# The first stage's causal mask for JC: a TensorE product replaced by a VectorE add in the bank

## Chip, core and metric

One core of one Trainium2 chip. The metric is the device time of one execution in microseconds, median over runs. All data are fp32 except where bf16 or the rounded form fp32r is named.

## What is computed

A decoder layer of three blocks on x of shape (4, 256, 256), each behind a norm and added to x: a 16-head causal self-attention with heads of 16, a block of 4 experts chosen by token id, and a block with its own 16-head attention (heads of 128) and a mixture of 16 experts, 4 for each token. The change lies in the first attention:

```python
def split_heads(x):
    return x.reshape(B, T, N_HEAD, hs).transpose(0, 2, 1, 3)
q = split_heads(idx @ Wq + bq)
k = split_heads(idx @ Wk + bk)
v = split_heads(idx @ Wv + bv)
scores = jnp.einsum('bhqd,bhkd->bhqk', q, k) * scale
causal = jnp.tril(jnp.ones((T, T), dtype=bool))
scores = jnp.where(causal, scores, -jnp.inf)
attn = jax.nn.softmax(scores, axis=-1)
out = jnp.einsum('bhqk,bhkd->bhqd', attn, v)
```

with B = 4, T = 256, N_HEAD = 16, hs = 16.

## The kernel before

The five engines run programs of their own that are written out by hand and meet at semaphores; each engine takes its instructions in order. There are eight PSUM banks of 512 fp32 columns.

**The first attention** is worked in 16 rounds n, each for one sample, one half of the channels and one half of that half's heads: four heads at a time. The queries are cut in two blocks of 128. A round has three jobs (`class Job`), each with a score bank of its own: JA and JB take the late queries of two heads each against all 256 keys, and JC takes the early queries of all four heads against the first 128 keys. Each fills one bank, 512 columns.

For each job, TensorE makes the scores (`pe_s1`, L490) and adds the causal mask to them by one more product, of a bf16 identity and the tile `trib` of zeros and -1e30 (L493): 256 columns for JA and JB, 512 for JC. VectorE takes the row maxima from the bank (`dve_max1`, L610), ScalarE the exponentials with their sums, one per head (`act_exp1`, L618), VectorE the reciprocals (L623), GpSimd multiplies (`pool_norm1`, L628), TensorE transposes the probabilities into a bank (`pe_t1`, L507), and a copy takes them out: ScalarE for JA (L636), VectorE for JB and JC (L644). When the three are out, TensorE multiplies by the values (`pe_pv1`, L523). VectorE takes that result out with its bias once in two rounds (`dve_o1`, L650).

**The order**, by the functions `pe_job`, `dve_job`, `act_job` and `pool_job`, which every engine calls for k = 0, 1, 2, ... with n = k // 3 and the jobs in turn:
- TensorE: JA's scores of n, JA's transposes of n-1, the products with the values of n-2; JB's scores, JB's transposes of n-1, the fill work of n (`F_JOBS`: projections L431 or L442 for later samples, the output projection L450, or transposes L457; rounds 8, 9, 11 and 12 have none); JC's scores, JC's transposes of n-1.
- VectorE: maximum of JA, reciprocal of JC of n-1, a part of the norm (L661, L665 or L677) in some rounds; maximum of JB, reciprocal of JA, copy of JB of n-1, L650 in some; maximum of JC, reciprocal of JB, copy of JC of n-1, an addition to x (L656) or a remainder (L220) in some.
- ScalarE: exponentials of JA, copy of JA of n-1; exponentials of JB, in rounds 6 to 12 the rounding of a weight (L750, L1055, L1061); exponentials of JC, L544, L546 or L604 in some.
- GpSimd: product of JC of n-1, then L554 and L556 in some rounds; of JA; remainders of weights (L760, L1070, L1065) in rounds 6 to 12 and L682 in rounds 0 to 3; of JB.

A job's score bank is written again once its exponentials are done. SyncE loads the stacked queries and keys of samples 2 and 3 (L579) when the jobs' score signals have come to the count of the sample that lay there before.

The expert stage follows (`pe_experts`, L228; `dve_experts` with L911, L939, L945), then the third block. 

Of the kernel before, what the change touches and what calls it, by code (L numbers as in the profile page):

```python
# [13 lines left out]
ALU = mybir.AluOpType  # L14
# [3 lines left out]
P = 128  # L18
# [11 lines left out]
HQ = HC // QUADS  # L30
# [35 lines left out]
def decoder_kernel(nc, x_in, tok_in, ctxT_in, wqT_in, wkT_in, wvT_in, woT_in, vec_in, bo_in, ffn_qk_in, ffn_v_in, ffn_o_in,  # L66
                   gate_in, sh_in, gu_in, wd_in, ln2_in, cst_in, ident_in, tri_in, out):
    with ExitStack() as ctx:
# [3 lines left out]
        def sem(name):  # L72
            return ctx.enter_context(nc.semaphore(name))
# [4 lines left out]
        def tmp(name, shape, dt=F32):  # L78
            return shared.enter_context(nc.sbuf_tensor(name, shape, dt))
# [30 lines left out]
        def early(name, shape, dt=F32):  # L110
            return prep.enter_context(nc.sbuf_tensor(name, shape, dt))
# [12 lines left out]
        trib = early("trib", [P, HQ, P], BF16)  # L124
        identb = early("identb", [P, P], BF16)
# [194 lines left out]
        qk1 = [tmp(f"qk1_{i}", [P, 1 + QUADS, HQ * CH, T], F32R) for i in range(2)]  # L320
# [17 lines left out]
        s_v1 = sem("s_v1")  # L338
        s_ve1 = sem("s_ve1")
        s_pv1 = sem("s_pv1")  # L340
        s_oe1 = sem("s_oe1")
        s_wo1 = sem("s_wo1")
        s_x1 = sem("s_x1")
# [30 lines left out]
        JA, JB, JC = Job("ja", (0, 1), True, 0), Job("jb", (2, 3), True, 1), Job("jc", (0, 1, 2, 3), False, 2)  # L374
        JOBS = (JA, JB, JC)

        def quad(n):
            return n // 4, n // 2 % 2, n % 2
# [102 lines left out]
        def pe_s1(pe, n, job):  # L481
            b, c, g = quad(n)
            load, times = stack_home(b, c)
            pe.wait_ge(s_qs[load], 96 * times)
            pe.wait_ge(s_ks[load][g], 48 * times)
            if n:
                pe.wait_ge(job.ex, len(job.heads) * n)
            rows = slice(P, 2 * P) if job.late else slice(0, P)
            for k, i in enumerate(job.heads):
                pe.matmul(job.scores()[:, k, :], qk1[b % 2][:, 0, c * HQ + i, rows],  # L490
                          qk1[b % 2][:, 1 + g, c * HQ + i, 0:job.keys], start=(k == 0), stop=False,
                          skip_group_check=True)
            pe.matmul(job.scores()[:, :, job.keys - P:job.keys], identb[:, :], trib[:, 0:len(job.heads), :],  # L493
                      start=False, stop=True, skip_group_check=True).then_inc(job.s, 1)

        def pe_t1(pe, n, job):
            pe.wait_ge(job.pn, n + 1)
# [29 lines left out]
        def pe_job(pe, k):  # L527

            n, job = k // 3, JOBS[k % 3]
            if n < NQ:  # L530
                pe_s1(pe, n, job)
            if k >= 3:
                pe_t1(pe, n - 1, job)
            if job is JA and n >= 2:
                pe_pv1(pe, n - 2)
            if job is JB and n < NQ:
                pe_fill1(pe, n)
# [27 lines left out]
        def stack_home(b, c):  # L565

            return ((c, 1), (2, 1), (0, 2), (2, 2))[b]
# [39 lines left out]

        def dve_max1(dve, n, job):
            dve.wait_ge(job.s, n + 1)
            dve.tensor_reduce(nmax1[:, n % 2, job.stats], job.scores(), AX.X, ALU.max, negate=True).then_inc(job.nm, 1)  # L610

        def act_exp1(act, n, job):
# [90 lines left out]
        def dve_job(dve, k):  # L703

            n, job = k // 3, JOBS[k % 3]
            if n < NQ:
                dve_max1(dve, n, job)
            if 1 <= k <= 3 * NQ:
                dve_recip1(dve, (k - 1) // 3, JOBS[(k - 1) % 3])
            if k >= 3 and job is not JA:  # L710
                dve_e1(dve, n - 1, job)
            dve_aux1(dve, k)
# [1513 lines left out]
```

## Time and profile before

| what | value |
|---|---|
| median of 3 runs | 668.37 us (667.96 to 669.76) |
| the profiled execution's own time | 669.59 us |
| its span | 667.8 us |
| mean granted TensorE clock | 0.977 |
| TensorE, VectorE, ScalarE, GpSimd busy | 615.2, 417.9, 352.5, 311.5 us |
| first mask product to last of the rounds (L493) | starts 25.1 to 113.1 us |

The span counts from the first to the last record of the profiled execution; its own time has what lies around it. Times in the rows are microseconds from the span's start. A matmul's end is modelled, and neighbouring durations overlap: how far one instruction pushes the next is read from the distance of two starts. Some matmul records are missing (40 of 48 of L493 are there, of JC's 8 of 16); a wait for a missing one shows as "remote".

### The profile page before, as it was taken

What the parts mean: (1) busy time and instruction counts of PE and PEld (TensorE: products, weight loads), DVE (VectorE), ACT (ScalarE), POOL (GpSimd) and SP (SyncE); (2) the same over time, 40 slices, a digit from 0 to 9 for tenths busy, and PEclk for the clock granted to TensorE, in tenths of its full rate; (3) what the DMA queues carried; (4) which work ended last, traced back from release to release, by engine and by line L of the source; (5) the groups of instructions that cost most, each with busy time, mean ns of one, the idle gap of its engine ahead of it and who ended that gap; (6) DMA issues with size and microseconds to landing.
All of it is one profiled execution on the core that took longest, in us unless ns stands there. A gap on an engine that the chain in (4) does not pass through costs nothing.

```text
span 667.8 us, 13445 instructions
## 1 busy us (share of the span) xinstructions
PE 615.2 (92%) x4135; PEld 537.6 (81%) x4145; DVE 417.9 (63%) x1087; ACT 352.5 (53%) x1120; POOL 311.5 (47%) x397
## 2 busy tenths in 40 slices
PE   7789888999889999999999999998997898887997
PEld 5668667899679999999999999987896787766874
DVE  5685887878556666666666666675895562332424
ACT  2567878443566565665657565664621443332320
POOL 7888887002743333333243433352016675666540
PEclk9799999999999999999999999998998987997999
DMA  5998920210000102020202020224805322223218
GB/s 173 221 133 214 159 35 1 81 68 2 1 1 2 64 0 63 0 63 0 63 0 63 0 63 0 81 89 96 221 23 159 116 87 79 88 84 90 72 67 312
DMA packets 27985, 52.36 MB, mean 78 GB/s; under 512 B 4235, under 2 KB 16011, under 8 KB 27851
## 3 DMA queue, kind: packets, MB, share of 16 engines
q1 hardware_dynamic: 22371, 38.79, 22.3%
q0 software_dynamic: 4512, 12.33, 5.8%
q10 hardware_dynamic: 1056, 0.66, 0.6%
q8 instruction: 25, 0.41, 0.3%
q14 instruction: 21, 0.17, 0.1%
HBM read 39.31 MB, written 12.45 MB: 78 GB/s over the span
## 4 chain that ended last, share of the span: by engine, by line
PE 64%; DVE 11%; issue 6%; ACT 5%; another core or an unknown queue 5%; POOL 4%; DMA 3%; SPq 1%; ACTq 0%; DVEq 0%; POOLq 0%
PE bank L228 41%; PE bank L1669 5%; PE bank L1142 2%; PE bank L1659 2%; DMA hx<-yb 2%; PE bank L507 2%; POOL p L628 2%; PE bank L1227 2%; PE bank L1133 1%; PE bank L1640 1%; PE bank L523 1%; DMA x<-in 1%; DVE k3l L1112 1%; PE bank L1597 1%
## 5 line engine op out<-in xcount | busy, mean ns | idle before, releaser
L281 POOL TENSOR_TENSOR p_sb<-p_sb,prec 128x256 f32<-128x256 f32 (+1 forms) x128 | 62.3, 508 | 172.3 <-DVE prec L275 172.3
L268 ACT ACTIVATE p_sb<-bank,nmax 128x256 f32<-128x256 f32 x64 | 30.4, 475 | 76.4 <-DVE nmax L261 76.4
L1884 DVE COPY hx<-bank 88x256 f32<-88x256 f32 x47 | 19.8, 420 | 74.6 <-PE bank L1659 35.0
L618 ACT ACTIVATE p<-bank,nmax 128x256 f32<-128x256 f32 (+1 forms) x128 | 52.6, 425 | 20.2 <-DVE nmax L610 19.6
L1484 POOL DMA_INDIRECT yb<-hx,dst x47 | 47.5, 1010 | 23.2 <-issue 11.7
L628 POOL TENSOR_TENSOR p<-p,rec 128x512 f32<-128x512 f32 x48 | 50.1, 1053 | 16.6 <-DVE rec L623 16.3
L228 PE MATMUL bank<-hTh,w3h 128*128 128x512 f32 x128 | 53.0, 414 | 1.8 <-DVE hTl L222 1.8
L228 PE MATMUL bank<-G,xTh 128*128 x188 | 52.6, 363 | 0.0
L1669 PE MATMUL bank<-wd,hx 88*128 x188 | 52.4, 405 | 0.0
L228 PE MATMUL bank<-hTh,w3l 128*128 128x512 f32 x128 | 50.4, 394 | 0.0
L228 PE MATMUL bank<-hTl,w3h 128*128 128x512 f32 x128 | 50.0, 391 | 0.0
L275 DVE RECIPROCAL prec<-psum_ 128x2 f32<-128x2 f32 x64 | 10.6, 166 | 62.7 <-ACT p_sb L270 62.7
L1479 POOL DMA_INDIRECT xg<-x2d,tok x24 | 23.5, 981 | 49.5 <-DVE sums L1857 31.7
L610 DVE TENSOR_REDUCE nmax<-bank 128x2 f32<-128x512 f32 (+1 forms) x48 | 32.7, 682 | 13.3 <-PE bank L493 7.5
L1537 ACT ACTIVATE hx<-bank 128x256 f32<-128x256 f32 x47 | 18.2, 387 | 42.6 <-PE bank L1669 25.0
L1531 ACT ACTIVATE hx<-bank 128x176 f32<-128x176 f32 x47 | 14.9, 318 | 46.9 <-PE bank L228 27.4
L228 PE MATMUL bank<-wv3h,hTh 128*128 128x256 f32 x128 | 37.1, 290 | 2.0 <-DVE q3l L1107 0.7
L1659 PE MATMUL bank<-ident,hx 128*88 128x128 f32 x94 | 19.5, 292 | 20.1 <-DVE hx L1878 15.9
L228 PE MATMUL bank<-wo3h,ctxTh 128*128 128x256 f32 x128 | 38.0, 297 | 0.0
L1669 PEld LDWEIGHTS bank<-wd,hx 88*128 88x128 f32 x188 | 34.3, 203 | 3.8
L1149 ACT ACTIVATE pt3h<-bank 128x256 fp32r<-128x256 f32 x64 | 25.2, 394 | 22.6 <-PE bank L1142 22.1
L507 PE MATMUL bank<-ident,p 128*128 128x128 f32 x192 | 30.6, 283 | 6.7 <-POOL p L628 5.8
(263 smaller groups left out, 2137.8 us busy)
## 6 DMA issues: line engine op xcount, KB each, us to landing
Gf<-in SPq DMA_DIRECT2D x16, 352.0 KB, 4.8
qk<-staged SPq DMA_DIRECT2D x36, 128.0 KB, 6.6
staged<-qk SPq DMA_DIRECT2D x8, 512.0 KB, 9.0
w<-in SPq DMA_DIRECT2D x16, 256.0 KB, 3.5
wd<-in SPq DMA_DIRECT2D x1, 2816.0 KB
wv<-in SPq DMA_DIRECT2D x9, 256.0 KB, 3.7
wo<-in SPq DMA_DIRECT2D x9, 256.0 KB, 2.8
hx<-yb SPq DMA_DIRECT2D x2, 1024.0 KB, 10.2
```

What stands on the lines that cost most here:

```text
L228: mm = pe.matmul(out, lhs[a], rhs[b], start=(start and i == 0), stop=(stop and i == 2), skip_group_check=check)
L268: act.activation(p_sb[:, k, 0:256], S_PS[k][:, 0:256], ACT.Exp, bias=nmax[:, k, 0:1], accum_out=sums[0]).then_inc(u.ex, 1)
L281: pool.tensor_tensor(p, p, r.to_broadcast(p.shape), ALU.mult).then_inc(u.pn, 1)
L507: mm = pe.transpose(ps[:, (k * job.keys // P + kb) * P:(k * job.keys // P + kb + 1) * P], job.probs(n % 2)[:, k, kb * P:(kb + 1) * P], ide ...
L610: dve.tensor_reduce(nmax1[:, n % 2, job.stats], job.scores(), AX.X, ALU.max, negate=True).then_inc(job.nm, 1)
L618: act.activation(job.probs(n % 2)[:, k, :], job.scores()[:, k, :], ACT.Exp, bias=nmax1[:, n % 2, i:i + 1], accum_out=sums1[:, n % 2, i:i + ...
L628: pool.tensor_tensor(p, p, rec1[:, n % 2, job.stats].unsqueeze(2).to_broadcast(p.shape), ALU.mult)\
L1149: act.activation(pt3[0][:, k, :], PT_PS[k][:, 0:256], ACT.Copy).then_inc(s_ph3, 1)
L1479: pool.indirect_dma_start(RG[s % RING], None, x2d[:, :], bass.IndirectOffsetOnAxis(ap=tok[:, s:s + 1], axis=0))\
L1484: pool.indirect_dma_start(yb[:, :], bass.IndirectOffsetOnAxis(ap=dst[:, s:s + 1], axis=0), ysb[:, s % 4, :], None)\
L1659: mm = pe.transpose(AT_PS[s % 2][0:DC, c * P:(c + 1) * P], amx[:, s % 2, c * DC:(c + 1) * DC], ident[:, :])
L1669: mm = pe.matmul(YS_PS[s % 2][:, 0:D], aT[:, s % 2, c, :], wd[:, bass.ds(e, 1), c, :].rearrange("p a n -> p (a n)"), start=(c == 0), stop= ...
```

## The change

JC's mask product is left out; its last score product carries the signal. VectorE, before JC's maximum, adds `trib` (128 x 4 x 128, bf16) to the score bank in place, and the maximum waits for that through a semaphore. JA and JB stay as they are.

```diff
+        s_mask = sem("s_mask")
...
             for k, i in enumerate(job.heads):
-                pe.matmul(job.scores()[:, k, :], qk1[b % 2][:, 0, c * HQ + i, rows],
-                          qk1[b % 2][:, 1 + g, c * HQ + i, 0:job.keys], start=(k == 0), stop=False,
-                          skip_group_check=True)
-            pe.matmul(job.scores()[:, :, job.keys - P:job.keys], identb[:, :], trib[:, 0:len(job.heads), :],
-                      start=False, stop=True, skip_group_check=True).then_inc(job.s, 1)
+                mm = pe.matmul(job.scores()[:, k, :], qk1[b % 2][:, 0, c * HQ + i, rows],
+                               qk1[b % 2][:, 1 + g, c * HQ + i, 0:job.keys], start=(k == 0),
+                               stop=(job is JC and k == HQ - 1), skip_group_check=True)
+            if job is not JC:
+                mm = pe.matmul(job.scores()[:, :, job.keys - P:job.keys], identb[:, :], trib[:, 0:len(job.heads), :],
+                               start=False, stop=True, skip_group_check=True)
+            mm.then_inc(job.s, 1)
...
         def dve_max1(dve, n, job):
             dve.wait_ge(job.s, n + 1)
+            if job is JC:
+                dve.tensor_tensor(job.scores(), job.scores(), trib[:, :, :], ALU.add).then_inc(s_mask, 1)
+                dve.wait_ge(s_mask, n + 1)
             dve.tensor_reduce(nmax1[:, n % 2, job.stats], job.scores(), AX.X, ALU.max, negate=True).then_inc(job.nm, 1)
```

## Rows read from the trace of the kernel before

**Rows 1.** The page, busy time, share of the span and instructions of each engine:
```profile
PE 615.2 (92%) x4135; PEld 537.6 (81%) x4145; DVE 417.9 (63%) x1087; ACT 352.5 (53%) x1120; POOL 311.5 (47%) x397
```
**Rows 2.** Windows: stretch, length, busy time of each engine, granted clock, DMA share, GB/s:
```profile
55.70:115.50 59.80, 51.76 (x469) 41.81 (x475) 47.84 (x115) 49.63 (x203) 48.49 (x51) 1.00 0.50 79
116.30:160.00 43.70, 43.70 (x288) 38.72 (x285) 36.25 (x71) 19.38 (x34) 4.56 (x7) 1.00 0.18 58
```
**Rows 3.** Waits of TensorE, 50 to 116 us: total, times, longest:
```profile
PE bank L523 <- issue: 2.9, 6, 0.6
PE bank L507 <- POOL p L628: 2.8, 6, 0.9
PE bank L523 <- DVE pt L644: 2.0, 6, 0.4
```
**Rows 4.** Timeline of TensorE around round 7's JC: start, duration, instruction, [idle before]:
```profile
70.72 0.75 PE L490 MATMUL bank<-qk 128*128 128x128 f32 x4
71.31 0.39 PE L493 MATMUL bank<-trib,identb 128*128 128x512 bf16 x1
71.54 0.60 PE L507 MATMUL bank<-ident,p 128*128 128x128 f32 x4
...
72.34 0.60 PE L507 MATMUL bank<-ident,p 128*128 128x128 f32 x4
73.38 0.86 PE L523 MATMUL bank<-pt,vb 128*32 128x256 f32 x16 [0.44 <-issue]
```
**Rows 5.** Timeline of VectorE, the same stretch:
```profile
71.74 0.69 DVE L610 TENSOR_REDUCE nmax<-bank 128x4 f32<-128x512 f32 x1 [0.89 <-PE bank L493]
...
72.42 0.67 DVE L644 COPY pt<-bank 128x512 f32<-128x512 f32 x1
```
**Rows 6.** Groups by line and form, VectorE, 50 to 113 us:
```profile
L610 DVE TENSOR_REDUCE nmax<-bank 128x4 f32<-128x512 f32 x11 | 7.5, 685 | 7.1 <-remote 5.5 <-PE bank L493 1.7
```
**Rows 7.** Timeline of VectorE and TensorE around round 11's JC:
```profile
92.63 0.68 DVE L610 TENSOR_REDUCE nmax<-bank 128x4 f32<-128x512 f32 x1
...
93.30 0.67 DVE L644 COPY pt<-bank 128x512 f32<-128x512 f32 x1
...
94.18 0.86 PE L523 MATMUL bank<-pt,vb 128*32 128x256 f32 x16 [0.62 <-issue]
```
**Rows 8.** Timeline of GpSimd, rounds 8 and 9:
```profile
79.02 3.04 POOL L628 TENSOR_TENSOR p<-p,rec 128x512 f32<-128x512 f32 x3
```
**Rows 9.** Timeline of TensorE, round 9, JB's transposes:
```profile
80.11 0.66 PE L507 MATMUL bank<-ident,p 128*128 128x128 f32 x4 [0.40 <-POOL p L628]
```
**Rows 10.** Timeline of VectorE, round 9, JB's copy:
```profile
80.81 0.69 DVE L644 COPY pt<-bank 128x512 f32<-128x512 f32 x1 [0.29 <-PE bank L507]
```
**Rows 11.** Timeline of TensorE, JA's transposes in rounds 3 and 4:
```profile
42.22 0.66 PE L507 MATMUL bank<-ident,p 128*128 128x128 f32 x4 [1.25 <-POOL p L628]
...
49.24 0.66 PE L507 MATMUL bank<-ident,p 128*128 128x128 f32 x4 [1.42 <-POOL p L628]
```
**Rows 12.** Timeline of VectorE, JC's copies in rounds 2 and 3:
```profile
40.90 0.67 DVE L644 COPY pt<-bank 128x512 f32<-128x512 f32 x1
...
47.74 0.67 DVE L644 COPY pt<-bank 128x512 f32<-128x512 f32 x1
```
**Rows 13.** Timeline of GpSimd, JB's product of round 1:
```profile
35.21 1.04 POOL L628 TENSOR_TENSOR p<-p,rec 128x512 f32<-128x512 f32 x1 [2.30 <-DVE rec L623]
```
**Rows 14.** Timeline of VectorE, head of the expert stage:
```profile
119.03 0.68 DVE L939 TENSOR_TENSOR zs<-zs,bank 128x512 f32<-128x512 f32 x1
119.74 0.69 DVE L945 TENSOR_TENSOR gu<-zs,onehot 128x512 f32<-128x512 f32 x1
120.35 0.68 DVE L644 COPY pt<-bank 128x512 f32<-128x512 f32 x1
```
**Rows 15.** Timeline of VectorE, round 12, the norm's two instructions:
```profile
94.98 2.23 DVE L677 TENSOR_SCALAR h<-x,mv,rstd 128x256 f32<-128x256 f32 x2
```
**Rows 16.** Windows, a stretch of the third block, columns as in rows 2:
```profile
608.00:612.00 4.00, 3.99 (x13) 3.51 (x14) 1.30 (x4) 0.99 (x4) 2.52 (x3) 0.50 0.27 70
```

## The prediction

> **What bounds the kernel now.** I began with the busy times. TensorE is busy for 92% of the span, VectorE for 63% [rows 1], which speaks for moving work from the first to the second. But that is a mean over stages. By stages [rows 2], TensorE is busy without a gap from 116.3 us on, in the expert stage, while in the attention rounds, where the change lies, it is busy for 51.8 us of 59.8 and VectorE for 47.8: no engine is full, so a chain across engines sets the pace. The waits name it. Between 50 and 116 us TensorE waited twelve times for the products of L523 (4.9 us: six put down to VectorE's copy L644, six to "issue") and six times, 2.8 us, with the transposes for GpSimd's product [rows 3].
>
> The order written out in the kernel explains those twelve. In round n (n = 0 to 15) VectorE takes the maximum of JC, the reciprocal of JB, then copies JC's transposes of round n-1 out of the bank (`dve_job`). TensorE's products L523, at the head of round n+1, need that copy. Round 7 shows it. TensorE starts JC's scores at 70.72 and the mask product at 71.31, for 0.39 us, so it ends at 71.70 [rows 4]. VectorE, idle for 0.89 us, starts the maximum at 71.74 and, behind a reciprocal, the copy at 72.42, to 73.09 [rows 5]. TensorE has done its last transposes at 72.94, waits 0.44 us, and starts L523 at 73.38, 0.29 us after the copy's end. L523 and the next round's JB scores, fill work and JC scores follow. So one loop runs through the maximum of JC once a round, and TensorE waits in it, not VectorE.
>
> **The mask product removed.** The next TensorE work starts 0.23 us after the mask product's start [rows 4], and 16 of them are 3.7 us of TensorE time. The last score product ends at 71.47 (70.72 + 0.75), against 71.70 for the mask: JC's signal comes 0.23 us earlier. The mask's weight load goes too; it lay beside other work.
>
> **The add put in.** It is a two-input 128x512 operation with one input in a bank. The nearest row is L939, 0.68 us; L945, which waits for L939's result, starts 0.71 us after it, while the copy behind L945, which doesn't, starts 0.61 after L945 [rows 14]. The new maximum waits for the add in the way L945 waits for L939: 0.71 us later than the add's start. What no row shows is VectorE writing into a bank. From below: all 128x512 rows I read lie at 0.67 to 0.69 us whatever the operation, so less than 0.6 is excluded. From above: the slowest two-step of VectorE here, L677 beside GpSimd work, took 2.23 us for two, 1.12 each [rows 15]. I take 0.71, the like-shaped row. The Trainium skill ("VectorE: DVE Perf Modes", the DRAIN section) says that a semaphore after each VectorE operation costs nothing extra against one at the end. By that rule the add would cost 0.61 like the copy behind L945, and the sum below would be 6.0 in place of 7.3; the two distances of [rows 14] speak against it.
>
> Queued behind the add and its wait on VectorE are the maximum of JC (for which ScalarE's four exponentials wait), the reciprocal of JB (GpSimd), the copy of JC (TensorE's L523) and all later VectorE work.
>
> **The sum, round by round.** In a round where VectorE waits for JC's scores, the step costs 0.71 - 0.23 = 0.48 us. In one where it comes to JC's maximum late, the earlier signal gives nothing: 0.71. Eleven maxima of JC lie between 50 and 113 us, with 7.1 us of idle time before them [rows 6]; going down VectorE's timeline, that idle time belongs to rounds 4, 5, 6, 7, 10 and 14, those with long fill work. In rounds 8, 9, 11, 12 and 13 there is none, nor in round 15, just behind that window; in round 11 the maximum starts at 92.63 with no wait before it, the copy at 93.30 and L523 at 94.18 [rows 7].
> - Rounds 4 to 7: 4 x 0.48 = 1.92. Rounds 10 and 14: 0.96.
> - Rounds 9, 11, 12, 13, 15: 5 x 0.71 = 3.55. The chain before the add starts at L523 (its JB scores, their maximum) or runs down VectorE without a gap, so nothing absorbs it.
> - Round 8: GpSimd had three products back to back from 79.02 [rows 8], and TensorE waited 0.40 us for them, to 80.11 [rows 9], and VectorE for TensorE 0.29 us, to 80.81 [rows 10]. This path (JB's exponentials, ctxT's rounding and remainder) passes round 8's add by. It hides 0.40: 0.31 is left.
> - Rounds 0 to 3: in round 0 the projections for sample 2 still lie between JC and the next use. At the head of rounds 3 and 4 TensorE waited 1.25 us (to 42.22) and 1.42 us (to 49.24) for GpSimd [rows 11], and GpSimd ran nearly unbroken from JB's product of round 1 at 35.21 [rows 13]. That product follows round 1's maximum of JC: 0.48. JC's copies of those rounds ended at 41.57 and 48.41 [rows 12]; with the 0.29 us of round 7 L523 could have gone at 41.86 and 48.70, but the transposes in front of it ended at 42.88 and 49.90: 1.0 and 1.2 us of slack. The two adds of rounds 2 and 3, 0.48 and 0.71, are 1.19 and fit in, all but some 0.1. Together 0.6.
>
> Sum: 1.92 + 0.96 + 3.55 + 0.31 + 0.6 = 7.3 us later at the head of the expert stage. From there TensorE is busy throughout [rows 2], and all stages behind start from its results, so the whole delay reaches the end. The profiled execution took 669.59 us with a span of 667.8; it would become 676.9. The median of the runs is 668.37, 1.2 below that execution, so I put the same sum on it: 675.7 us. No DMA is moved; SyncE's waits on the jobs' signals before the loads of samples 2 and 3 are met no later than VectorE's own work.
>
> **Rivals.**
> - *Faster: TensorE's work is what counts.* Place: every JC round. If the add fell into VectorE's idle time, 16 x 0.23 = 3.7 us would go: 664.7. It decides where L523 has slack of 0.48 us or more behind the copy. For it: 7.1 us of idle time before JC's maxima [rows 6]. Against: that idle time is a wait for JC's scores, not slack after them, and TensorE waits for L523 in all twelve rounds [rows 3]. 5%.
> - *No change.* The chain goes around JC as in round 8 in nearly all rounds, over GpSimd, which TensorE waited for 2.8 us in six waits [rows 3]. About 0.1 a round: +1 us, 669.4. 5%.
> - *Half hidden.* Only the rounds without idle time pay, 3.9 us, or only those with it, 2.9; what GpSimd and ScalarE have queued hides the rest. +3.5: 671.9. 12%.
> - *The maximum follows the add at the plain distance*, 0.61 as the copy behind L945 [rows 14], in the 13 rounds that pay (1 and 4 to 15): 13 x 0.10 = 1.3 less, 674.4. 12%. This is what the sentence of the Trainium skill above would give.
> - *Writing the bank is dear.* At 1.12 in place of 0.71, 13 x 0.41 = 5.3 more: 681.0. For: no row shows it. Against: all operations that read a bank cost the same. 10%.
> - *The clock falls.* TensorE's share in the rounds sinks from 87% to 51.8 - 2.3 of 59.8 + 6, 75%. In the third block there is a stretch, 608 to 612 us, with a granted clock of 0.50, that is 1.2 GHz [rows 16]; one such stretch costs 2 us, two of them 4: some 680. Against: it stood at 1.00 from 55.7 to 115.5 [rows 2], with no TensorE wait over 0.9 us [rows 3]. 5%.
> - *The forecast*: 51%.
>
> The removed product is really gone from TensorE and replaced in the one job named, so a change that does nothing isn't among them.
>
> **The numbers.** The likeliest case gives 675.7. The range leaves out both the faster and the no-change case (10%) and the dear bank (10%), and takes in the others: 671.2 to 679.8. A measurement of this kernel tells 0.3%, 2 us, from no change. Faster by more: 0.05. Within: 0.06. Slower by more: 0.89.
>
> **What would show it.** Right: 16 adds of about 0.68 us, the maximum 0.71 after each; in the rounds with long fill work the add starts 0.04 us after JC's last score product; L523's wait grows in place of vanishing, and TensorE's busy time falls by 4 to 6 us (16 x 0.23 by distance, 16 x 0.39 by duration) while the expert stage begins at about 123.6 in place of 116.3; L523 still starts 0.2 to 0.3 us behind the copy. The stages after it keep their lengths. Wrong: the transposes waiting for GpSimd take L523's place (half hidden), an add over 0.9 us, the maximum 0.60 behind it, a granted clock under 1.00 between 60 and 120 us, or the expert stage starting at 116 or before.

## The result, and the profile after

The changed kernel took 676.94 us (median of 10 runs, 671.92 to 683.43) against 668.2 us (666.47 to 671.16) before. The medians lie 8.7 us apart; the ratio, which leaves out the one execution in the slow state (683.43), is 1.0116, or 7.75 us, with a 95% interval from 1.0084 to 1.0149, or 5.6 to 10 us more. The profiled execution took 676.63 us with a span of 674.8, 7.0 over the span before.

Busy times of the profile after, the line of [rows 1]:

```profile
PE 615.2 (91%) x4127; PEld 537.2 (80%) x4129; DVE 428.4 (63%) x1103; ACT 352.7 (52%) x1120; POOL 312.3 (46%) x397
```

VectorE has 10.5 us more, near 16 adds of 0.7. TensorE shows the same 615.2 us. The windows below answer to [rows 2]; the first goes from round 5's L523 (now L526) to round 16's:

```profile
58.10:125.10 67.00, 51.57 (x463) 41.29 (x463) 55.27 (x126) 49.86 (x203) 48.88 (x51) 0.97 0.42 64
125.90:169.60 43.70, 43.70 (x288) 38.73 (x285) 36.36 (x71) 19.50 (x34) 4.56 (x7) 1.00 0.17 57
```

The eleven rounds take 67.0 us in place of 59.8, with nearly the same TensorE busy time and 7.4 us more of VectorE's. The expert stage takes 43.7 us as before, on a later start. The waits of TensorE, 52 to 126 us, answer to [rows 3]:

```profile
PE bank L526 <- issue: 7.1, 6, 1.5
PE bank L526 <- DVE pt L650: 6.2, 6, 1.2
PE bank L510 <- POOL p L634: 2.6, 6, 0.9
```

The wait in front of the products with the values went from 4.9 to 13.3 us. Round 7, TensorE's timeline, for [rows 4]:

```profile
73.97 0.74 PE L491 MATMUL bank<-qk 128*128 128x128 f32 x4
74.55 0.62 PE L510 MATMUL bank<-ident,p 128*128 128x128 f32 x4
...
75.38 0.60 PE L510 MATMUL bank<-ident,p 128*128 128x128 f32 x4
77.05 0.86 PE L526 MATMUL bank<-pt,vb 128*32 128x256 f32 x16 [1.07 <-issue]
```

and VectorE's, for [rows 5]:

```profile
74.75 0.70 DVE L614 TENSOR_TENSOR bank<-bank,trib 128x512 f32<-128x512 f32 x1 [0.51 <-PE bank L491]
75.49 0.69 DVE L616 TENSOR_REDUCE nmax<-bank 128x4 f32<-128x512 f32 x1
...
76.17 0.67 DVE L650 COPY pt<-bank 128x512 f32<-128x512 f32 x1
```

JC's scores end at 74.71 and the add starts 0.04 us later; the maximum starts 0.74 us after the add, the copy 0.68 after that, and ends at 76.84; L526 starts 0.21 us behind it. TensorE is done at 75.98 and waits 1.07 us, not 0.44. Round 11 has no VectorE wait in front of the add, as it had none before [rows 7]:

```profile
99.14 0.69 DVE L614 TENSOR_TENSOR bank<-bank,trib 128x512 f32<-128x512 f32 x1
99.87 0.69 DVE L616 TENSOR_REDUCE nmax<-bank 128x4 f32<-128x512 f32 x1
...
100.55 0.67 DVE L650 COPY pt<-bank 128x512 f32<-128x512 f32 x1
...
101.42 0.86 PE L526 MATMUL bank<-pt,vb 128*32 128x256 f32 x16 [1.34 <-issue]
```

The 16 adds are alike, by the view of the source line:

```profile
L614 DVE TENSOR_TENSOR bank<-bank,trib x16: 678/696/700, 28.0 to 122.9; 128x512 f32<-128x512 f32 x16
```

So an add that writes into the bank takes as long, to 0.01 us, as L939, which reads a bank and writes the tile `zs` (677/689/689 ns before). The Trainium skill ("VectorE: DVE Perf Modes", the TRN2 errata section) gives 691 ns for an fp32 tensor_tensor of 512 elements. The adds' median of 696 lies within 1% of it, though they have a bank on both sides and a bf16 second input.

The starts of the products with the values mark the rounds. The distance from the start at the head of round n to the next holds the add of round n. In us, from the two timelines of TensorE:

| round | before | after | more | predicted |
|---|---|---|---|---|
| 2, 3 | 6.84, 7.02 | 6.83, 7.03 | 0.00 | 0.1 |
| 4, 5, 6 | 5.86, 5.80, 5.85 | 6.35, 6.31, 6.35 | 0.49, 0.51, 0.50 | 0.48 each |
| 7 | 6.04 | 6.31 | 0.27 | 0.48 |
| 8, 9 | 4.92, 5.06 | 5.73, 6.59 | 0.81, 1.53 | 0.31, 0.71 |
| 10 | 5.84 | 6.43 | 0.59 | 0.48 |
| 11, 12, 13 | 4.98, 5.81, 4.69 | 5.62, 6.27, 5.39 | 0.64, 0.46, 0.70 | 0.71 each |
| 14, 15 | 5.85, 4.97 | 6.36, 5.70 | 0.51, 0.73 | 0.48, 0.71 |

Round 9 stands out. TensorE's timeline and a window show why:

```profile
82.78 1.51 PE L526 MATMUL bank<-pt,vb 128*32 128x256 f32 x16 [1.00 <-DVE pt L650]
```

```profile
82.80:86.00 3.20, 3.20 (x25) 2.31 (x26) 1.22 (x4) 2.01 (x9) 2.00 (x3) 0.52 1.14 139
```

The granted clock is 0.52 there, near 1.2 GHz, behind a wait of 1.00 us, and the sixteen products take 1.51 us, not 0.86. In e8 below, where the clock stays at 1.00, round 9 takes 5.40: the fall cost 1.19 us, the add 0.34. (Round 9's add costs so little because a wait of 0.40 us for GpSimd went with it.) The adds of rounds 2 to 15 then come to 6.55 us, and with round 1 (from the end of JC's score products to L523 or L526, 1.87 us before, 2.37 after: 0.50) to 7.05.

The expert stage starts at 125.93 in place of 116.29, 9.64 us later: 7.05 of the adds, 1.19 of that fall, 0.27 that JA's first scores were late and 1.13 by which JC's scores of round 1 slipped further, under a clock that stayed low for longer. The same 2 us of both kernels, before and after:

```profile
32.00:34.00 2.00, 2.00 (x12) 1.75 (x11) 2.00 (x3) 0.31 (x2) 0.91 (x1) 0.88 0.34 123
32.00:34.00 2.00, 2.00 (x6) 1.55 (x6) 2.00 (x4) 1.26 (x5) 2.00 (x2) 0.50 0.46 182
```

Whether the change made the start late or the clock low there isn't shown. By the end of the third block's attention (TensorE's products of zeros, 461.75 and 469.82) the difference is 8.07, at the end of the span 7.0. The first step of that is again the clock, in the kernel before:

```profile
450.00:456.00 6.00, 4.67 (x25) 4.46 (x26) 3.08 (x9) 2.06 (x7) 2.08 (x3) 0.72 0.00 0
```

The same stretch of the changed kernel (449.6 to 461 us) has 1.00.

### The profile page after: what moved, and what is told of

It reads as the page before. It is cut to its first block, busy times and chain, and to the rows that moved or that the text cites. A ratio compares the mean times of both kernels' runs of the same rounds, so it can differ in the third digit from the quotient of the medians.

```text
span 674.8 us, 13437 instructions
## 1 busy us (share of the span) xinstructions
PE 615.2 (91%) x4127; PEld 537.2 (80%) x4129; DVE 428.4 (63%) x1103; ACT 352.7 (52%) x1120; POOL 312.3 (46%) x397
## 4 chain that ended last, share of the span: by engine, by line
PE 66%; DVE 11%; issue 6%; ACT 5%; POOL 5%; DMA 3%; another core or an unknown queue 3%; SPq 1%; ACTq 0%; DVEq 0%; POOLq 0%
PE bank L228 42%; PE bank L1675 6%; PE bank L1148 2%; POOL p L634 2%; DMA hx<-yb 2%; PE bank L1665 2%; PE bank L1603 2%; PE bank L510 2%; PE bank L1233 1%; PE bank L1646 1%; PE bank L1139 1%; PE bank L491 1%; PE bank L526 1%; DMA x<-in 1%
```

## The experiments

All ratios are to the kernel before, with their 95% intervals.

**Product and add apart.** e1 takes the product away and puts nothing in:

```diff
             dve.wait_ge(job.s, n + 1)
-            if job is JC:
-                dve.tensor_tensor(job.scores(), job.scores(), trib[:, :, :], ALU.add).then_inc(s_mask, 1)
-                dve.wait_ge(s_mask, n + 1)
```

(against the changed kernel).

> JC's mask product is taken away and no add put in: JC's early queries see keys they should not, so this part of the mask is left out. Theory (the loop runs through JC's maximum and the copy to L523): only the rounds in which VectorE waits for JC's scores gain, 1, 4 to 7, 10 and 14, 0.23 us each: 1.6 us less than before, ratio 0.998. Rival (TensorE's work counts): 16 x 0.23 = 3.7 us less, 0.9945. Rival (JC is not on the chain): no change.

Measured: 1.0003 (0.9974 to 1.0032). The gain of 3.7 us, 0.9945, lies outside. By the timeline the distances of rounds 4 to 7, 10 and 14 shrank by 0.17, 0.22, 0.22, 0.08, 0.14 and 0.23 us; the rounds without a VectorE wait changed by less than 0.1, and the expert stage started at 115.24, 1.05 us earlier, two thirds of the 1.6 expected. Part of the rest went to GpSimd: TensorE's waits for its product rose from 2.8 to 3.4 us. Both that and no change lie in the interval of the time; the trace tells them apart. VectorE still waits 0.89 us in round 7, and its maximum starts 0.57 us sooner than in the kernel before:

```profile
71.17 0.69 DVE L613 TENSOR_REDUCE nmax<-bank 128x4 f32<-128x512 f32 x1 [0.89 <-PE bank L491]
```

e2 keeps the product and puts the add in too (against the kernel before):

```diff
+        s_mask = sem("s_mask")
...
             dve.wait_ge(job.s, n + 1)
+            if job is JC:
+                dve.tensor_tensor(job.scores(), job.scores(), trib[:, :, :], ALU.add).then_inc(s_mask, 1)
+                dve.wait_ge(s_mask, n + 1)
```

> VectorE's add is put in and TensorE's product stays (the mask is added twice, which gives the same probabilities). Theory: 0.71 us in rounds 1, 4 to 7, 9 to 15, that is 12 x 0.71 = 8.5, plus 0.3 for round 8 and some 0.3 for rounds 2 and 3: 9.1 us more than before, ratio 1.0136, and 1.5 to 2 us above the changed kernel. Rival (the loss comes from TensorE being less busy and its clock falling, the add itself being hidden): at most 1 to 2 us more than before, since TensorE keeps its work.

Measured: 1.0175 (1.0129 to 1.0221), 679.06 us, or 11.7 us more; the 9.1 expected lies just inside the interval. Rounds 4 to 7 are 0.73, 0.74, 0.74 and 0.49 longer than before, rounds 10 and 14 0.82 and 0.74: about 0.23 more than in the changed kernel, as JC's signal comes no earlier here. Rounds 8, 9 (by e8), 11, 12 and 15 are as in the changed kernel. Two rounds stand out. Round 13 is 2.15 longer, under a granted clock of 0.54 and 0.61 from 108 to 112 us. Round 3 is 0.92 longer, and GpSimd, which ran unbroken there, waits for JC's reciprocal:

```profile
47.38 1.04 POOL L632 TENSOR_TENSOR p<-p,rec 128x512 f32<-128x512 f32 x1 [1.31 <-DVE rec L627]
```

The slack of rounds 2 and 3, 1.2 us by the prediction, would be overdrawn by 0.2 only (2 x 0.71). What else was late stands in front of that reciprocal on VectorE, two instructions on the experts' `onehot` tiles, in e2 and in the changed kernel:

```profile
43.44 3.18 DVE L909 TENSOR_TENSOR onehot<-onehot 128x1024 bf16<-128x1024 bf16 x2
43.88 2.18 DVE L911 TENSOR_TENSOR onehot<-onehot 128x1024 bf16<-128x1024 bf16 x2
```

The same pair took 1.00 us longer in e2. Over all thirteen traces it takes 2.17 to 3.18 us.

TensorE kept all its work and the time rose further, so the lost TensorE work doesn't make the loss; the rounds that stand at a clock of 1.00 put it on the add.

**The rounds apart.** e3 and e4 make the change in some rounds only:

```diff
+ADD_IN = (8, 9, 11, 12, 13, 15)
...
-                               stop=(job is JC and k == HQ - 1), skip_group_check=True)
-            if job is not JC:
+                               stop=(job is JC and n in ADD_IN and k == HQ - 1), skip_group_check=True)
+            if job is not JC or n not in ADD_IN:
...
-            if job is JC:
+            if job is JC and n in ADD_IN:
```

(against the changed kernel; e4 has `(0, 1, 2, 3, 4, 5, 6, 7, 10, 14)`).

> The change in rounds 8, 9, 11, 12, 13 and 15 alone, where VectorE comes to JC's maximum without a wait. Theory: 5 x 0.71 + 0.31 = 3.9 us more than before, ratio 1.0058. Rival (VectorE has idle time in every round that takes the add): none.

> The change in the other ten rounds, 0 to 7, 10 and 14, where VectorE mostly waits for JC's scores. Theory: 6 x 0.48 + 0.6 = 3.5 us more than before, ratio 1.0052; with the lower clock of the first rounds up to 4.5. Rival (the idle time before JC's maximum hides the add): less than before by up to 10 x 0.23 = 2.3 us.

Measured: 1.0061 (1.0033 to 1.0089) and 1.0071 (1.004 to 1.0101), that is 4.1 and 4.7 us against 3.9 and 3.5 to 4.5 expected; neither "none" nor a gain is possible. In e3, rounds 8, 11, 12 and 15 are 0.81, 0.65, 0.46 and 0.73 longer, rounds 4 to 6 not at all. Rounds 9 and 13 are 1.52 and 1.87 longer, each with a clock fall like round 9's in the changed kernel (down to 0.50 in 80 to 82 and 104 to 106 us), 1.18 and 1.17 us beyond the 0.34 and 0.70 of the add. In e4, rounds 4 to 7, 10 and 14 are 0.49, 0.51, 0.51, 0.26, 0.60 and 0.50 longer, and the others within 0.1. Each round carries its own add.

**VectorE's order.** e5 (on the kernel before) and e6 (on the changed one) copy first. The edit of e5; in e6 the add stands where JC's maximum stood:

```diff
         def dve_job(dve, k):
-            if n < NQ:
-                dve_max1(dve, n, job)
+            if n < NQ and job is not JC:
+                dve_max1(dve, n, job)
             if 1 <= k <= 3 * NQ:
                 dve_recip1(dve, (k - 1) // 3, JOBS[(k - 1) % 3])
             if k >= 3 and job is not JA:
                 dve_e1(dve, n - 1, job)
+            if n < NQ and job is JC:
+                dve_max1(dve, n, job)
```

> The kernel before (product on TensorE, no add), but VectorE copies JC's transposes of the round before it takes JC's maximum. Theory (L523 waits for the copy, and the maximum stands in front of the copy): in rounds with fill work the copy then waits only for JC's transposes, which end 0.44 us after the mask product, and L523 starts 0.25 us earlier; in the rounds without, up to 0.6 us earlier, partly given back by JC's later exponentials. 2 to 3 us less than before, ratio 0.996, and L523's waits shrink to under 0.2 us. Rival (VectorE's total work a round bounds): no change.

> The changed kernel with VectorE's order add, reciprocal of JB, copy of JC, maximum of JC. Theory: L523 is then released by add + copy and not add + maximum + copy, so rounds with fill work come out 0.25 us shorter than before the change, and only the rounds in which VectorE has no idle time pay for the add, some 0.6 us in five of them: 1 to 2 us more than before, ratio 1.002, and 6 us less than the changed kernel. Rival (the exponentials of JC, not the copy, hold the loop): at or above the changed kernel, 1.012 or more.

Both theories missed, and e6's rival, that JC's exponentials hold the loop, came close: 1.0119 (1.0081 to 1.0158) and 1.0106 (1.0066 to 1.0147). L523's waits did shrink in e5, to 1.9 us in nine waits between 50 and 125 us, and rounds 4 and 14 took 0.23 us less than before, but rounds 5, 6 and 8 grew from 5.80, 5.85 and 4.92 to 6.76, 6.72 and 6.21. VectorE's timeline of e6 shows what is late instead:

```profile
82.16 1.27 DVE L620 TENSOR_REDUCE nmax<-bank 128x4 f32<-128x512 f32 x2
84.41 0.18 DVE L633 RECIPROCAL rec<-sums 128x4 f32<-128x4 f32 x1 [0.98 <-ACT p L628]
```

JC's maximum comes last, its four exponentials start late, and VectorE, in order, stands 0.98 us at their reciprocal. The clock was low just there, but the same 0.98 stands in seven other rounds of e6 between 50 and 125 us; in the kernel before it was 0.49 at most. In e5 TensorE's fill work waits too, for ScalarE's evictions, which are queued behind the same exponentials:

```profile
65.05 1.99 PE L450 MATMUL bank<-wo,o 128*128 128x256 f32 x8 [0.76 <-ACT qk L546]
```

So behind JC's maximum there is a second loop, over the exponentials, and in most rounds it is close enough behind the one over the copy and L523 that putting the maximum later costs more than the earlier copy gives. The add stands in front of both, which fits its costing its full length in both orders.

**The wait for VectorE's own result.** e7 puts JB's reciprocal between add and maximum:

```diff
+        def dve_mask1(dve, n):
+            dve.wait_ge(JC.s, n + 1)
+            dve.tensor_tensor(JC.scores(), JC.scores(), trib[:, :, :], ALU.add).then_inc(s_mask, 1)
...
-            if n < NQ:
+            if n < NQ and job is JC:
+                dve_mask1(dve, n)
+            elif n < NQ:
                 dve_max1(dve, n, job)
             if 1 <= k <= 3 * NQ:
                 dve_recip1(dve, (k - 1) // 3, JOBS[(k - 1) % 3])
+            if n < NQ and job is JC:
+                dve_max1(dve, n, job)
```

(against the changed kernel; `dve_max1` keeps the wait on `s_mask`).

> The changed kernel with JB's reciprocal between the add and the maximum that waits for it. Theory: the maximum starts no later (the add's result is what it waits for, 0.72 us after the add's start), and the reciprocal's 0.08 us behind it goes: the rounds from L523 to L523 shorten by 0.05 to 0.1 us, 1 us in all, ratio 1.010. Rival (a wait of VectorE for its own result costs nothing, the distance is the operations'): the maximum starts 0.80 us after the add and nothing is gained.

Measured: 1.0123 (1.0073 to 1.0174), no different from the changed kernel in the time; the 1 us expected didn't show there. The timeline decides:

```profile
79.08 0.68 DVE L613 TENSOR_TENSOR bank<-bank,trib 128x512 f32<-128x512 f32 x1
79.67 0.15 DVE L633 RECIPROCAL rec<-sums 128x2 f32<-128x2 f32 x1
79.79 0.69 DVE L620 TENSOR_REDUCE nmax<-bank 128x4 f32<-128x512 f32 x1
```

The reciprocal, which needs nothing of the add, starts 0.59 us after it; the maximum 0.71 after it, with the reciprocal as without. Ten of the rounds 4 to 15 are 0.05 to 0.07 us shorter than in the changed kernel (round 9 against e8), round 8 is as long, and round 12 is 0.44 shorter, as the norm's two instructions took 1.52 us there and not 1.95. So the wait on the own result costs 0.12 us here over the plain distance.

**The clock.** e8 fills TensorE's wait in the changed kernel:

```diff
+WARM1 = 3
...
+            if job is JA and 2 <= n < NQ:
+                pe.wait_ge(JB.ex, 2 * n)
+                for _ in range(WARM1):
+                    pe.matmul(JB.bank[:, :], zb[:, 0:P], zb[:, :], start=True, stop=True, skip_group_check=True)
             if job is JA and n >= 2:
                 pe_pv1(pe, n - 2)
```

> The changed kernel with three products of zeros, 512 columns each (0.65 us together at the full clock), on TensorE in front of L523 in rounds 2 to 15, into JB's score bank, which the scores then overwrite: TensorE works in place of waiting. Theory (the part of the loss beyond 7.3 us comes from the granted clock falling in longer waits): no stretch under 1.00 between 60 and 120 us, no L523 group over 1.0 us long, rounds without a fall as long as in the changed kernel or at most 0.1 us longer, 1 to 2 us less in all, ratio 1.009. Rival (the falls have nothing to do with the waits, or cost nothing): as the changed kernel, 1.012, or 0.1 a round above.

Measured: 1.013 (1.0093 to 1.0166). Its rounds 4 to 15 are the changed kernel's to 0.01 us, but for round 9 at 5.40. The clock held there and fell elsewhere, at the head of the expert stage, behind the last wait in front of the values, which at 1.34 us wasn't filled:

```profile
82.00:86.00 4.00, 3.42 (x36) 2.66 (x36) 3.07 (x8) 3.84 (x17) 3.56 (x4) 1.00 1.13 123
122.00:128.00 6.00, 4.66 (x30) 3.44 (x29) 2.20 (x6) 3.87 (x11) 2.62 (x3) 0.72 0.01 3
```

The part about the rounds held, the gain in the total didn't come. Over all executions the mean granted clock of the span has the same median, 0.977, before (67 executions) and after (12). At an equal mean clock the changed kernel is still longer: 7.7 us by the medians of the executions at 0.978 and above (26 and 5), 9.4 of those at 0.975 and below (23 and 5). So the loss as a whole isn't the clock's. But a fall of 3 us is only some 0.002 of that mean, too little to be told by it. And between 40 and 116 us the clock fell in the traces of the changed kernel, e2, e3 (twice) and e6, each time behind a wait of TensorE of 1.0 to 1.1 us, and not in those of the kernel before, e1, e9 and e11, where L523 waits 0.62 us at most. Yet most waits as long had no fall behind them: e4 and e7 have several, the kernel before has 1.25 and 1.42 us [rows 11]. So up to about 1 us of the loss may come by such falls; no run settles it.

**TensorE's order.** e9 (on the kernel before) and e10 (on the changed one) put JB's scores in front of L523; e11 is e9 with JB's reciprocal behind JC's copy from round 4 on:

```diff
             if n < NQ:
                 pe_s1(pe, n, job)
+            if job is JB and n >= 2:
+                pe_pv1(pe, n - 2)
             if k >= 3:
                 pe_t1(pe, n - 1, job)
-            if job is JA and n >= 2:
-                pe_pv1(pe, n - 2)
```

> The kernel before, with TensorE's order JB's scores of n, L523 of n-2 in place of L523, JB's scores. Theory (each round waits at L523 for the copy, and JB's scores and so JB's maximum stand behind it): the waits in front of L523, 0.18 to 0.62 us, are filled with JB's 0.55 us of scores, and rounds without a VectorE wait gain nothing: 2 to 4 us less than before, ratio 0.9955. Rival (the loop closes over VectorE or GpSimd anyway): no change.

> The same order in the changed kernel, where L523 is waited for 0.7 to 1.5 us. Theory: JB's 0.55 us of scores go into that wait in some ten rounds, 4 to 5 us less than the changed kernel, ratio to before 1.005. Rival: 1.011, as the changed kernel.

> As e9, and from round 4 on JB's reciprocal goes behind JC's copy on VectorE. Theory: the copy starts 0.08 us earlier in each of twelve rounds, up to 0.9 us less than e9. Rival (GpSimd, which waits for that reciprocal, comes 0.6 us later and sets the pace): at or above e9.

Measured: 0.9989 (0.996 to 1.0018), 1.0078 (1.0047 to 1.0109) and 1.0003 (0.9975 to 1.0032). For e9 the expected 0.9955 lies outside, and e11 gained nothing over e9, as its rival said. The waits of TensorE in e9, 50 to 116 us:

```profile
PE bank L507 <- POOL p L628: 4.4, 7, 0.9
PE bank L523 <- issue: 1.1, 3, 0.6
PE bank L507 <- ACT pt L636: 0.7, 1, 0.7
```

L523's waits went from 4.9 to 1.1 us, but GpSimd's product took 1.6 of them over (2.8 to 4.4), and from round 2's L523 to round 16's the rounds gained only 1.03 us. In e10 rounds 4 to 7 take 5.95, 6.13, 6.23 and 6.08, each 0.12 to 0.40 less than in the changed kernel, and the rounds together 2.2 less once the changed kernel's clock fall is taken out: half of what was expected. The order takes back a part of the change's loss by filling the wait. None of the versions is measurably faster than the kernel before; e9 and e11 can't be told from it.

## Why the prediction was right, point by point

- **The loop.** That the rounds close over JC's maximum, and that the idle time in front of it is a wait and not slack, was shown by e1, e2, e3 and e4: the product's removal alone gives 1.05 us, not 3.7, and each add lengthens its own round. That the loop runs on over the copy and L523 is half of the matter: e5 and e6 show a second loop, over JC's exponentials, close behind. The prediction named the exponentials only as queued behind the add; it didn't see that they hold the pace once the copy is freed.
- **The price of the add.** Predicted 0.71, taken from the like-shaped row; measured 0.71 to 0.74, with 0.73 to 0.74 where VectorE had waited. The dear bank write (1.12) didn't occur. That less than 0.6 is excluded was too strong: four casts of 128x512 on VectorE (L554) take 0.42 to 1.18 us in the kernel before.
- **The maximum at the plain distance.** The rival of 0.61 is out: 0.71 in e7, with an operation in between that started at 0.59. The Trainium skill's sentence on the semaphore ("VectorE: DVE Perf Modes", the DRAIN section) compares copies with a semaphore behind each and behind the last alone. The prediction read it as saying that the wait costs nothing; for an operation that waits for the one in front, the measurement here decides against that reading.
- **The sum.** 7.3 predicted, 7.05 by the distances (0.50 for round 1, 0.00 for 2 and 3, 6.55 for the rest against 6.74), 7.75 by the ratio with an interval from 5.6 to 10. The forecast median of 675.7 us is 1.2 below the measured one, and the span grew by 7.0 in the profiled execution; that this is near 7.05 is in part luck, as 9.64 us at the head of the expert stage, 2.6 of them late start and clock, shrank behind it by a fall that the kernel before had. Mis-sized terms: round 7 (0.48 predicted, 0.27 measured), where JB's transposes follow L523 in 1.25 us and followed it in 1.35 before; rounds 8 and 9 (0.31 and 0.71 predicted, 0.81 and 0.34 measured, together 1.15 for 1.02), where the path over GpSimd hides its 0.40 in round 9's distance and not in round 8's, and round 8 pays 0.10 over the add, unexplained; round 10 (0.48, 0.59), where L526 started 0.33 us behind the copy and L523 0.25; round 12 (0.71, 0.46), where the norm's two instructions took 1.95 us and not the 2.23 of [rows 15].
- **The clock.** Held for unlikely and partly seen: one stretch at 0.52 in the rounds, 1.19 us in the profiled execution. The step that no stretch between 60 and 120 us would fall under 1.00 was wrong for this execution. Over all executions the mean clock is the same in both kernels and doesn't carry the difference, but falls in the rounds came only where TensorE's waits had grown, and their share, up to about 1 us, stays open.
- **Signs that missed.** TensorE's busy time was to fall by 4 to 6 us and stayed at 615.2. The records of eight of the sixteen products were missing before, so only 3.1 us of it could go (8 x 0.39), and the clock moves it as much: e2, which has all the work of both, shows 611.8 with a mean clock of 0.985. The sign was a poor one. The expert stage was expected at 123.6 and started at 125.93; of the 2.3 between, 1.4 is the first rounds (late start and clock) and 1.19 the later fall, against 0.25 less of the adds.
- **The stages behind** kept their lengths but for clock falls: 43.7 us for the expert stage in both.

## What to carry to other kernels

An engine at 92% of the span can have waits of its own in the very stage that is changed: look for the one instruction at which it waits in every round, and follow the order of the queues back from there. Idle time in front of an operation is slack only if the operation's result is early where it is used. If it isn't, an operation put there costs its full length, less the time by which its input now comes earlier. When one loop is shortened, price the next one before expecting a gain: here freeing the copy only uncovered the exponentials, and freeing L523 uncovered GpSimd.

## What the runs showed of the hardware

A VectorE add of 128x512 with its output in the bank it reads takes 0.68 to 0.70 us, as one that reads a bank and writes elsewhere (0.68 to 0.69, L939). An operation of VectorE that waits for the result in front of it starts 0.71 to 0.74 us after it, one that doesn't 0.59 to 0.61 (e7). The same two VectorE instructions, with nothing in a bank, can take quite different times at the same place of the program: the `onehot` pair 2.17 to 3.18 us, the norm's pair of round 12 1.43 to 2.25 us, over the thirteen traces. TensorE's granted clock fell to about half for some 3 us behind a wait of 1.00 us in round 9 of the changed kernel, which cost 1.19 us, and not behind waits of 1.34 and 1.48 us in other rounds of the same execution; with the wait filled in e8 it fell at another place.
